# Two pipelined attention layers: the exponentials are issued ahead of the projections' rounding copies on ACT

### What does this kernel compute?

```python
def _L0_xattn_ref(q, k, v, time_lengths, mask, Wq, Wk, Wv, Wd, W1, b1, W2, b2, g1, be1, g2, be2):   # 16 heads of 16
    ...
    score = jnp.einsum('bhqd,bhkd->bhqk', qh, kh) / scale + mask
    attn = jax.nn.softmax(score, axis=-1)
    z = jnp.einsum('bhqk,bhkd->bhqd', attn, vh)
    z = z.transpose(0, 2, 1, 3).reshape(B, S, D)
    z = z @ Wd
    x = layernorm(z, g1, be1) + q
    ff = jax.nn.relu(x @ W1 + b1) @ W2 + b2
    return layernorm(ff + x, g2, be2)

def _L1_xattn_ref(q_in, k_in, v_in, Wq, Wk, Wv, Wo):   # 16 heads of 64
    ...
    q, k, v = (proj(q_in, Wq), proj(k_in, Wk), proj(v_in, Wv))
    score = jnp.einsum('bhqd,bhkd->bhqk', q, k) / jnp.sqrt(jnp.float32(DIM_KEY))
    p = jax.nn.softmax(score, axis=-1)
    out = jnp.einsum('bhqk,bhkd->bhqd', p, v)
    out = out.transpose(0, 2, 1, 3).reshape(b, s, HEADS * DIM_KEY)
    return out @ Wo
```

### What does the change do?

In both layers the loop over the outlets moves from ahead of the two exponentials of the step to behind them. The same instructions are issued with the same waits; each engine but ACT keeps its order. In the second layer the wait for the exponentials and the release of the scores' bank stay ahead of the outlets.

```diff
@@ -495,9 +495,6 @@
                             nc.scalar.copy(zT[0][:, z, :], ps_z[:, 0:S]).then_inc(z_hi_done, 1)
-                        for slot, m, off in outlets:
-                            if slot == s and b.on(off) and m not in ("V", "O", "Y"):
-                                outlet(b, m, off)
                         if b.on(0):
                             act.wait_ge(max_done, b.at()(2 * STEPS, 2 * s + 2))
@@ -506,6 +503,9 @@
                                                      accum_out=sums[:, s % SB, qt:qt + 1]).then_inc(exp_done, 1)
+                        for slot, m, off in outlets:
+                            if slot == s and b.on(off) and m not in ("V", "O", "Y"):
+                                outlet(b, m, off)
@@ -956,9 +956,6 @@
                             nc.scalar.copy(zT[0][:, b.par(off), 2 * zp:2 * zp + 2, :], ps_z[:, :, :]).then_inc(z_hi_done, 1)
-                        for slot, m, off in outlets:
-                            if slot == s and b.on(off) and m[0] not in "VO":
-                                outlet(b, m, off)
                         if b.on(0):
                             act.wait_ge(minus_max_done, b.at()(STEPS, s + 1))
@@ -969,6 +966,9 @@
                             act.wait_ge(exp_done, b.at()(2 * STEPS, 2 * s + 2))
                             act.sem_inc(scores_free, 1)
+                        for slot, m, off in outlets:
+                            if slot == s and b.on(off) and m[0] not in "VO":
+                                outlet(b, m, off)
```

### What did one profiled run look like?

How to read it: one execution, slowest core, us unless ns; L and a number is a source line. 1 busy time by engine, 2 the same in 40 slices (tenths; PEclk the granted TensorE clock), 3 DMA queues, 4 the chain that set the end, 5 groups by cost and what they waited for, 6 DMA issues and landing times. The chain is left out here.

```text
span 4495.1 us, 90252 instructions
## 1 busy us (share of the span) xinstructions
PE 3554.3 (79%) x29891; PEld 2987.8 (66%) x29900; DVE 2863.8 (64%) x7220; ACT 2605.3 (58%) x6616; POOL 1475.6 (33%) x1619
## 2 busy tenths in 40 slices
PE   5888888888888846649999999999999868860039
PEld 4777777777777732337877888787788768760039
DVE  5666766666776646865555555555556456668777
ACT  4666666666666615536666666666666534469643
POOL 3555555555555520003333333333333300000000
PEclk9999999999999977879999999999999989885569
DMA  2000100010000011240010010001001035100433
GB/s 65 25 25 25 32 30 25 25 36 25 25 32 30 16 36 61 64 154 18 29 33 25 25 36 25 25 29 33 25 25 32 15 129 189 47 28 0 168 103 110
DMA packets 167783, 210.72 MB, mean 47 GB/s; under 512 B 11489, under 2 KB 157665, under 8 KB 167394
## 3 DMA queue, kind: packets, MB, share of 16 engines
q1 hardware_dynamic: 162786, 180.60, 12.6%
q10 hardware_dynamic: 4608, 25.17, 1.7%
HBM read 130.23 MB, written 75.50 MB: 46 GB/s over the span
## 5 line engine op out<-in xcount | busy, mean ns | idle before, releaser
L1082 POOL TENSOR_TENSOR a_probs<-a_exps,a_inv_sums 128x512 f32<-128x512 f32 x512 | 533.4, 1042 | 841.0 <-DVE a_inv_sums L1052 834.7
L654 POOL TENSOR_TENSOR a_probs<-a_exps,a_inv_sums 128x512 f32<-128x512 f32 x512 | 535.0, 1045 | 511.3 <-DVE a_inv_sums L624 510.0
L506 ACT ACTIVATE a_exps<-a_scores_masked,a_minus_max 128x256 f32<-128x256 f32 x1024 | 513.5, 506 | 269.1 <-DVE a_minus_max L615 269.1
L950 ACT COPY a_pT<-a_ps_pT 128x512 f32<-128x512 f32 x512 | 301.0, 588 | 500.6 <-PE a_ps_pT L908 473.5
L967 ACT ACTIVATE a_exps<-a_ps_scores,a_minus_max 128x256 f32<-128x256 f32 x1024 | 482.7, 484 | 71.8 <-DVE a_minus_max L1045 71.8
L615 DVE CUSTOM_DVE_ANT_0 a_scores_masked<-a_ps_scores,a_minus_mask 128x256 f32<-128x256 f32 x1024 | 392.3, 421 | 163.8 <-PE a_ps_scores L406 128.9
L489 ACT COPY a_pT<-a_ps_pT 128x512 f32<-128x512 f32 x512 | 294.8, 576 | 317.1 <-PE a_ps_pT L441 317.0
L1045 DVE TENSOR_REDUCE a_minus_max<-a_ps_scores 128x2 f32<-128x512 f32 x512 | 349.5, 683 | 133.2 <-PE a_ps_scores L873 130.8
L441 PE MATMUL a_ps_pT<-c_ident,a_probs 128*128 128x128 f32 x2048 | 338.6, 290 | 85.7 <-POOL a_probs L654 44.1
L441 PEld LDWEIGHTS a_ps_pT<-c_ident,a_probs 128*128 128x128 f32 x2048 | 230.6, 145 | 167.7 <-POOL a_probs L654 84.0
L908 PE MATMUL a_ps_pT<-c_ident,a_probs 128*128 128x128 f32 x2048 | 323.7, 281 | 19.8 <-ACT a_pT L950 19.6
(11 more groups left out here) (321 smaller groups left out, 12312.6 us busy)
## 6 DMA issues: line engine op xcount, KB each, us to landing
up_dram<-f1u_staged ACTq DMA_DIRECT2D x32, 768.0 KB, 3.9
f1b_up<-up_dram SPq DMA_DIRECT2D x32, 768.0 KB, 4.2
a_ctx<-in_ctx SPq DMA_DIRECT2D x64, 256.0 KB, 3.3
x<-a_x_new SPq DMA_DIRECT2D x64, 256.0 KB, 2.1
xn<-a_xn_new SPq DMA_DIRECT2D x64, 256.0 KB, 2.2
a_x<-in_x SPq DMA_DIRECT2D x32, 256.0 KB, 3.6
a_x_res<-in_x SPq DMA_DIRECT2D x32, 256.0 KB, 3.0
f0u_xn<-xn SPq DMA_DIRECT2D x16, 512.0 KB, 3.8
```

The source lines that it names most:

```text
L506: nc.scalar.activation(exps[:, s % EB, qt, :], scores_masked[:, s % MB, qt, :], ACT.Exp, bias=minus_max[:, s % SB, qt:qt + 1], scale=-1.0, ...
L654: nc.gpsimd.tensor_tensor(probs[:, r % PB], exps[:, r % EB], inv_sums[:, r % SB, :].unsqueeze(2).broadcast_to([P, TT, S]), ALU.mult).then_ ...
L950: nc.scalar.copy(pT[:, z % ZB, :, j, :], ps_pT[:].rearrange("p k q c -> p k (q c)")).then_inc(pT_done, 1)
L1082: nc.gpsimd.tensor_tensor(probs[:, r % PB], exps[:, r % EB], inv_sums[:, r % SB, :].unsqueeze(2).broadcast_to([P, TT, S]), ALU.mult).then_ ...
```

### What were the times without the change?

| what | value |
|---|---|
| measured time, median of 3 | 4491.95 us (4489.6 to 4500.45) |
| the profiled execution | 4496.96 us, its span 4495.1 us |
| PE busy | 3554.3 us (79%) |
| DVE busy | 2863.8 us (64%) |
| ACT busy | 2605.3 us (58%) |
| POOL busy | 1475.6 us (33%) |
| exponential of the second layer, L967 | 1024 of 484 ns, and 1024 accumulator reads of 212 ns |
| pT copy of the second layer, L950 | 512 of 588 ns |
| maximum of the second layer, L1045 | 512 of 683 ns |
| mean granted clock of TensorE | 0.913 of full speed |

### What happened to the run time?

New time over old: 1.1089, so slower.

The kernel takes 4979.35 us (4976.87 to 5001.13) against 4494.66 us before (the median of four runs; the table ahead has the first three), a ratio of 1.1089 with a 95% interval of 1.1072 to 1.1106: 485 us slower. It was forecast slower, but the forecast of 4720 us missed by more than half of the loss, and the range ended at 4850 us.

A forecast was written before the change was run, and what follows sets the result against it. TensorE was taken to bound both layers; added waits of 147 us in the second and 118 us in the first, together 265 us, less some 35 us for overlap, gave 4720 us from 4494.66 us, range 4590 to 4850.

The forecast's parts named there:

- Which engine bounds: Both attention layers: TensorE bounds them, busy 945.8 of 1100 us in the first and 1257.8 of 1300 us in the second.
- that the slack was gone: Second layer, odd slots without scores: 1.63 us available against 1.88 us of copies and subtraction, so the whole 1.05 us reaches TensorE.
- the weight load's wait of 0.40 us: Second layer: TensorE's weight load already waits about 0.40 us for DVE's subtraction, three times a batch.
- the 1.63 us from transposes to next granule: Second layer, odd slot without scores: transposes end at 2905.21, next granule starts at 2906.84, read as the room for an outlet.
- the five places that were counted: Second layer, each batch: three odd-slot granules and O behind XT lose 1.05 us each, an even slot about 0.4 us.
- The term for the output projection O: Second layer: O, waiting behind the outlet of XT, loses one more 1.05 us a batch.
- The clock: Second layer: a TensorE that waits more may be granted a lower clock, as 0.95 in the first against 1.00; no size given.
- 265 us forecast: Both layers: TensorE's added waits together, 147 us in the second layer and 118 us in the first.
- 4.6 us a batch (147 us): Second layer: added TensorE waits at odd slots, O and an even slot, 147 us in 32 batches.
- 118 us: First layer: H0, H3 and Y lose 1.05 us each, three even slots 0.4 us; 4.4 us a batch, less 0.7 us.
- The 35 us taken off for waits that overlap: Both layers: some 35 us subtracted from the 265 us of added waits because waits overlap.
- The gain on the other side: First layer: probabilities that come sooner may give back 0.7 us a batch of the 4.4 us lost.

### Why was the prediction wrong in size?

**The main cause.** A projection's result leaves its PSUM bank by an outlet: a rounding copy on ACT, then a subtraction on DVE that frees the bank. The two exponentials of a step, 1.05 us, now stand on ACT ahead of the rounding copy, and TensorE, which bounds both layers, waits for the bank. TensorE's idle time in the two layers rose from 274 to 595 us (+321), and the same matmuls took 156 us more of busy time at a lower granted clock. The loss follows the delay. With the outlets ahead of the exponentials, but behind ACT's wait for the step's maximum, it was 76 us; behind one exponential 209 us; behind both, but in the second layer ahead of ACT's wait for its own exponentials, 401 us; behind that wait too, as changed, 485 us. With one single outlet of the second layer moved it was 66 us.

**Where the miss lies.** 4720 us were forecast and 4979 measured. Of the 259 us between them 156 are the clock, 56 are waits above those counted, 35 are what was taken off for overlap, and some 11 lie outside the two layers and in the base time.

**Which engine bounds, and that the slack was gone: right.** The prediction read from the weight load's wait of 0.40 us that an outlet had no slack left in odd steps. Two details of that reading are off and change no term. A bank is emptied in the step before the granule (the piece of a projection) that needs it, not in the same step. And the 1.63 us from transposes to next granule was read where DVE alone empties the bank, so it shows TensorE's own pace and no outlet of ACT. The trace of the changed kernel shows one batch of the second layer with waits of 1.92, 1.25, 1.25, 0.67 and 1.85 us, at the five places that were counted: three odd steps, one even one, and O behind XT. The term for the output projection O behind the outlet of the transposed input, XT, was 1.05 us a batch or 34 us, and measured 34.0 us when that outlet alone was moved. So close an agreement is in part luck: the move also put the outlet behind ACT's wait for its own exponentials, which the term does not hold, and with that wait behind the outlets O waited 1.59 us, not 1.87.

**The clock: named as a risk and priced at nothing.** This is the step that failed most. The prediction said that a TensorE that waits more may be granted a lower clock, and left it out of the sum. It measured 156 us, a third of the loss. That this is the clock the records bear out: time at half clock rose from 8 to 161 us in the second layer and from 164 to 328 us in the first, and half of these rises, 77 and 82 us, is an estimate of what they cost, against 82 and 74 us of added busy time. For the second layer a row to price it was there: the first layer, with 14% of idle time, had 0.95 against 1.00. On the second layer's 1500 us of busy time that would have been an estimate of some 79 us. The first layer's own fall, from 0.95 to 0.91, no row before foretold.

**The waits: 265 us forecast, 321 us measured.** For the second layer it was 4.6 us a batch (147 us) against 187 / 32 = 5.8 us. The missing term is in the code that the change moved past: in the second layer the outlets also came behind ACT's wait for the end of its own exponentials, 0.17 us of idle time and about 0.1 us of lost overlap. With that wait put behind the outlets the kernel took 4896.09 us, 41 us less idle and 44 us less busy time in the second layer, and 146 us of added waits were left there. Single waits still differ from their terms, as the exponentials may themselves wait for a late maximum: the wait of 1.92 us is the one whose exponentials waited 0.56 us for it. For the first layer 118 us were forecast and 135 us measured. That nearness is partly luck. With DVE taking the maxima of two heads together in even steps, which cuts the circle of delays told next, the move added 57 us of waits there. So, as far as this order shows, the terms were too large, and the circle, which the forecast did not have, made up for it.

**The 35 us taken off for waits that overlap: wrong in sign.** Nothing shows the delays overlapping; in part they fed each other. An outlet that waits for the exponentials holds DVE's next maximum back, which holds the next exponentials and outlet back: a ring. In the second layer ACT's exponentials waited 52.1 us for maxima in 1200 us before, and 143.5 us after. With the maxima of two heads taken together in even steps, which cuts the ring in odd ones, the move of the outlets cost 342 us, not 485 (that order of DVE by itself changed nothing in total, 4495.7 us). So this cut takes away 29% of the loss, mostly in the first layer, where 102 of 208 us go with it. In the second 231 of 269 us stay, so the ring is not the main cause there; in the first it is about half. What the ring costs in even steps is not known.

**The gain on the other side: small.** Exponentials that start sooner did shorten TensorE's waits for the probabilities in the first layer: 32.1 us over the stretch 300:1400 before, 4.9 us after (22 and about 20 batches), some 1.2 us a batch. The prediction had 0.7 us. It is inside the net figure of 135 us of idle time.

**What stays open.** The clock's part cannot be taken apart further by these runs: in the first layer the busy time stayed 76 us up when half of the delay was taken away, while in the second it came back to within 10 us. Which waits of the first layer keep its clock down was not tried.

### What carries over to other kernels?

On an in-order engine, work that another engine waits for to free a buffer goes ahead of work that has steps of slack; before two blocks swap places, read how long the freed buffer's next user already waits, since a wait above zero says that there is no slack to take the delay up (here a wait of 0.79 us grew by 1.09 us when 1.05 us of exponentials, and ACT's wait for their end, went ahead of the outlet). Then price the bounding TensorE's waits twice, once as time and once as granted clock, and look at every wait that the block is moved past, those of the engine for itself too. Last, follow the delayed result round: if it comes back to the engine that delayed it, the delays can chain rather than overlap.

### What did the runs show of the hardware?

The granted clock fell behind single waits that are short. In the kernel after, with matmuls on either side, TensorE's busy time and clock in stretches of 2 us (columns: stretch, length, PE busy, clock, DMA share, GB/s):

```profile
3012.00:3014.00 2.00, 1.97 (x18) 1.00 0.38 131
3014.00:3016.00 2.00, 0.12 (x1) 1.00 0.03 8
3016.00:3018.00 2.00, 2.00 (x12) 0.67 0.26 87
3018.00:3020.00 2.00, 2.00 (x15) 0.50 0.94 297
```

The engine is idle for 1.92 us from 3014, works again at full clock, and less than 1 us later it is at the half one (1.2 GHz of 2.4), while it is fully busy. The timeline of that stretch shows what that costs:

```profile
3016.34 0.28 PE L71 MATMUL a_ps_misc<-a_cT_hi,a_wk_lo 128*128 128x256 f32 x1
3016.46 0.28 PE L72 MATMUL a_ps_misc<-a_cT_lo,a_wk_hi 128*128 128x256 f32 x1
...
3017.13 0.42 PE L73 MATMUL a_ps_misc<-a_cT_hi,a_wk_hi 128*128 128x256 f32 x1
3017.34 0.41 PE L71 MATMUL a_ps_misc<-a_cT_hi,a_wk_lo 128*128 128x256 f32 x1
```

The matmuls start 0.12 us apart at full clock and 0.21 us apart at half clock. In the second layer of the kernel before no wait for a bank was longer than 0.8 us in 2300:3500, and the clock records of the layer have 8 us at half clock; in the kernel after 161 us; with the outlets between the exponentials 3 us. In this last kernel the waits were, in 2500:3500:

```profile
PE a_ps_misc L71 <- DVE a_kT_lo L1018: 49.6, 59, 1.8
PE a_ps_misc L71 <- DVE a_xT_lo L1018: 21.3, 19, 1.1
```

That is 0.84 and 1.12 us a wait, the longest 1.8 us. When one outlet was moved, and one wait a batch grew from 0.79 to 1.88 us, 34 us of added waits brought 28 us of added busy time with them. These lengths are of the second layer alone. In the first layer of the kernel before, 16 of the 30 stretches at half clock inside it began within 4 us behind a wait of 1.2 us, and none longer in these 4 us.

The Trainium skill, "TensorE: Matmul & The Clock Gate", section "A second HAM failure mode: psum-queue depth-cycling", tells of a kernel whose TensorE idles briefly and often between groups of matmuls, and whose clock swings between half and full, so that throughput is lost though the median matmul runs at full clock. This case's trace agrees: the second layer after has 46 stretches at half clock among full ones, and in both layers the same matmuls took 156 us more.
